# Dense down products as one f32 product each, operands unsplit, with three evictions per batch on ScalarE

## The edit

The hidden rows are written once, as f32, into one of four rooms (`hid`); the down weights are loaded as they are (`wdown`); the down product is one f32 matmul. The high and low parts of hidden rows and down weights are gone, so 20 weight pieces are split instead of 24. ScalarE, not VectorE, evicts both copies of the transposed tokens (`xT2`) and the transposed routing weights (`wT`).

```diff
-        ws0 = sb("ws0", [P, 3, 2, CHUNK], F32R)
+        ws0 = sb("ws0", [P, 2, 2, CHUNK], F32R)
+        wdown = sb("wdown", [P, CHUNK])
+        hid = sb("hid", [P, HID_ROOMS, GT])            # HID_ROOMS = 4
 ...
 # GpSimd, per unit
-                if n < LOW_ON_DVE:
-                    pool.wait_ge(hi_ready, n + 1)
-                    nc.gpsimd.tensor_tensor(hs(n)[:, 1, :], h32[:, n % 2, :], hs(n)[:, 0, :].bitcast(F32),
-                                            ALU.subtract).then_inc(lo_ready, 1)
-                    if wi < 24 and n % 2 == 1:
+                if wi < SPLITS and n % 2 == 1:         # SPLITS = 20
 ...
 # ScalarE
+                elif name == "xT2":
+                    act.wait_ge(misc_full, misc_index(task) + 1)
+                    nc.scalar.copy(xs[:, 0, S * b:S * (b + 1)], m[:, 0:S])
+                    nc.scalar.copy(cls32[:, b % 2, :], m[:, 0:S]).then_inc(cls_ready, 1)
+                elif name == "wT":
+                    if b >= 2:
+                        act.wait_ge(route_out[b - 2], 16)
+                    evict(task, wT[0:E_ROUTED, b % 2, :], m[0:E_ROUTED, 0:S])
 ...
+                if s == 3 * PAIRS + 2:
+                    nc.scalar.dma_start(wdown[:, :], experts[:, 2, :]).then_inc(in_wdown, 16)
-                if s % 3 == 2 and 1 <= s // 3 <= 12:
+                if s % 3 == 2 and 1 <= s // 3 <= 8:
                     split_weights(s // 3 - 1)
-            def hidden_high(n):
-                act.wait_ge(hidden_ready, n + 1)
-                if n >= 3:
-                    act.wait_ge(y_done, n - 2)
-                nc.scalar.copy(hs(n)[:, 0, :], h32[:, n % 2, :]).then_inc(hi_ready, 1)
 ...
 # VectorE
                 elif name == "xT2":
-                    then(nc.vector.tensor_copy(cls32[:, b % 2, :], m[:, 0:S]))
-                    then(nc.vector.tensor_copy(xs[:, 0, cols], m[:, 0:S]))
+                    dve.wait_ge(cls_ready, b + 1)
 ...
-                elif name == "wT":
-                    nc.vector.tensor_copy(wT[0:E_ROUTED, b % 2, :], m[0:E_ROUTED, 0:S]).then_inc(misc_dve, 1)
 ...
-                if n >= 2:
-                    dve.wait_ge(lo_ready, n - 1)
-                nc.vector.tensor_tensor(h32[:, n % 2, :], sg[:, n % 2, :], gate_bank(n),
+                if n >= HID_ROOMS:
+                    dve.wait_ge(y_done, n - HID_ROOMS + 1)
+                nc.vector.tensor_tensor(hid[:, n % HID_ROOMS, :], sg[:, n % 2, :], gate_bank(n),
                                         ALU.mult).then_inc(hidden_ready, 1)
 ...
 # TensorE, down(n)
-                pe.wait_ge(hi_ready, n + 1)
-                if n < LOW_ON_DVE:
-                    pe.wait_ge(lo_ready, n + 1)
-                else:
-                    pe.wait_ge(last_lo_ready, n - LOW_ON_DVE + 1)
+                pe.wait_ge(hidden_ready, n + 1)
 ...
-                split3(psum[:, 5, :], ws0[:, 2, 0, cols], ws0[:, 2, 1, cols], hs(n)[:, 0, :], hs(n)[:, 1, :],
-                       u == 0, u == UNITS - 1).then_inc(y_done, 1)
+                    pe.wait_ge(in_wdown, 16)
+                mm(psum[:, 5, :], wdown[:, P * u:P * (u + 1)], hid[:, n % HID_ROOMS, :], u == 0, u == UNITS - 1).then_inc(y_done, 1)
```

More of the change, by code:

```diff
@@ L55 @@
 N_DENSE = GROUPS * UNITS
-LOW_ON_DVE = N_DENSE - 1
+HID_ROOMS = 4
+SPLITS = 20
 HID = CHUNK // E1
@@ L61 @@
 EXPERT_W = UP_W + DOWN_W
-LATE_ROOMS = 18
 SM = {}
@@ L93 @@
     "xT": "act", "qproj": "dve", "kproj": "dve", "vproj": "dve", "maxT": "dve", "ctx0": "dve",
-    "ctx1": "dve", "ctxT": "act", "oproj": "dve", "xT2": "dve", "logits": "dve", "wT": "dve", "yT": "dve",
+    "ctx1": "dve", "ctxT": "act", "oproj": "dve", "xT2": "dve", "logits": "dve", "wT": "act", "yT": "dve",
     "k1proj": "act", "xT3": "act", "q1": "act", "s1": "act", "s1_": "act", "pT": "act", "pT_": "dve", "pv1": "act",
@@ L298, in build @@
         ones_rows = sem("ones_rows")
-        in_raw = [sem(f"in_raw{i}") for i in range(12)]
+        in_raw = [sem(f"in_raw{i}") for i in range(SPLITS // 2)]
+        in_wdown = sem("in_wdown")
         scratch_k = [sem(f"scratch_k{b}") for b in range(B)]
@@ L321, in build @@
             sem(n) for n in ("hidden_ready", "up_read", "nm1_ready", "dve_consts", "qk_ready", "x4_ready"))
-        last_lo_ready, csum_done = sem("last_lo_ready"), sem("csum_done")
+        csum_done, cls_ready = sem("csum_done"), sem("cls_ready")
         rw_ready, skip_normed, rms_ready, shift_ready = (
             sem(n) for n in ("rw_ready", "skip_normed", "rms_ready", "shift_ready"))
[L326 to L330, removed]
+        rstd_ready, qks_ready, pool_consts, wsplit, acc4_ready = (
+            sem(n) for n in ("rstd_ready", "qks_ready", "pool_consts", "wsplit", "acc4_ready"))
+        exps_done, pv_evicted, act_exp_rt, silu_ready, y_evicted, whi_ready, xsq_done, qhi_ready = (
+            sem(n) for n in ("exps_done", "pv_evicted", "act_exp_rt", "silu_ready", "y_evicted",
                              "whi_ready", "xsq_done", "qhi_ready"))
@@ L334, in build @@
             sem(n) for n in ("notfull_done", "scores_max", "scores_exp", "pv_done", "gates_done", "ups_done", "y_done"))
[L336 to L343, removed]
         def gate_bank(n):
@@ L458, in route_batch @@
             def route_batch(b):
-                sp.wait_ge(misc_dve, misc_reads(("wT", b)))
+                sp.wait_ge(misc_act, misc_reads(("wT", b)))
                 sp.dma_start(route[:, S * b:S * (b + 1)], wT[0:E_ROUTED, b % 2, :]).then_inc(route_out[b], 16)
@@ L553, in split_weights @@
                 pool.wait_ge(whi_ready, i + 1)
-                ws = ws0[:, c, :, 512 * q:512 * (q + 1)] if c < 3 else we[:, :, 512 * (i - 12):512 * (i - 11)]
+                ws = ws0[:, c, :, 512 * q:512 * (q + 1)] if c < 2 else we[:, :, 512 * (i - 8):512 * (i - 7)]
                 src = raw[:, (i // 2) % 2, 512 * (q % 2):512 * (q % 2 + 1)]
@@ L572, in _ @@
                         inv_sqrt(ln_index(1, b), ln_index(1, b) % 2)
-                if s % 3 == 2 and s > 2 and wi < 12:
+                if s % 3 == 2 and s > 2 and wi < 8:
                     split_weights(wi)
@@ L590, in late_task @@
                     if b == 0:
-                        pool.wait_ge(wsplit, 24)
+                        pool.wait_ge(wsplit, SPLITS)
                     else:
@@ L618, in _ @@
                         late_task(name, b)
-                if n < LOW_ON_DVE:
-                    pool.wait_ge(hi_ready, n + 1)
-                    nc.gpsimd.tensor_tensor(hs(n)[:, 1, :], h32[:, n % 2, :], hs(n)[:, 0, :].bitcast(F32),
-                                            ALU.subtract).then_inc(lo_ready, 1)
-                    if wi < 24 and n % 2 == 1:
-                        split_weights(wi)
-                        wi += 1
+                if wi < SPLITS and n % 2 == 1:
+                    split_weights(wi)
+                    wi += 1
             for name, b in unit_tasks(N_DENSE, 0):
@@ L650, in split_weights @@
                     act.wait_ge(in_raw[i // 2], 16)
-                if q % 2 == 0 and 2 <= i < 22:
+                if q % 2 == 0 and 2 <= i < SPLITS - 2:
                     act.wait_ge(wsplit, i)
@@ L655, in split_weights @@
                     nc.scalar.dma_start(raw[:, k % 2, :],
-                                        experts[:, k // 2, 1024 * (k % 2):1024 * (k % 2 + 1)]).then_inc(in_raw[k], 16)
-                if i == 12:
+                                        experts[:, k // 2 if k < 4 else k // 2 + 1, 1024 * (k % 2):1024 * (k % 2 + 1)]
+                                        ).then_inc(in_raw[k], 16)
+                if i == 8:
                     act.wait_ge(scores_exp, A_SLOTS)
-                if i == 23:
-                    act.wait_ge(y_done, LATE_ROOMS)
-                ws = ws0[:, c, :, 512 * q:512 * (q + 1)] if c < 3 else we[:, :, 512 * (i - 12):512 * (i - 11)]
+                ws = ws0[:, c, :, 512 * q:512 * (q + 1)] if c < 2 else we[:, :, 512 * (i - 8):512 * (i - 7)]
                 src = raw[:, (i // 2) % 2, 512 * (q % 2):512 * (q % 2 + 1)]
@@ L759, in _ @@
                         nc.scalar.dma_start(raw[:, k, :], experts[:, 0, 1024 * k:1024 * (k + 1)]).then_inc(in_raw[k], 16)
-                if s % 3 == 2 and 1 <= s // 3 <= 12:
+                if s == 3 * PAIRS + 2:
+                    nc.scalar.dma_start(wdown[:, :], experts[:, 2, :]).then_inc(in_wdown, 16)
+                if s % 3 == 2 and 1 <= s // 3 <= 8:
                     split_weights(s // 3 - 1)
-            def hidden_high(n):
-                act.wait_ge(hidden_ready, n + 1)
-                if n >= 3:
-                    act.wait_ge(y_done, n - 2)
-                nc.scalar.copy(hs(n)[:, 0, :], h32[:, n % 2, :]).then_inc(hi_ready, 1)
-            wi = 12
+            wi = 8
             for n in range(N_DENSE):
@@ L773, in _ @@
                 nc.scalar.activation(gate_bank(n), gate_bank(n), ACT.Silu).then_inc(silu_ready, 1)
-                if wi < 24 and n % 2 == 1:
+                if wi < SPLITS and n % 2 == 1:
```

(21 more changed lines are left out.)

## The computation

```python
logits = x @ classifier_weight.T
scores = jax.nn.softmax(logits, axis=-1)
_, topk_idx = jax.lax.top_k(scores + e_score_correction_bias[None, :], 6)
topk_w = jnp.take_along_axis(scores, topk_idx, axis=1) * 2.5
w_full = jnp.zeros((T, 40)).at[jnp.arange(T)[:, None], topk_idx].add(topk_w)
out = x * w_full[:, 32:].sum(axis=-1, keepdims=True)
for e in range(32):                                  # a scan
    gate, up = jnp.split(x @ Wgu[e].T, 2, axis=-1)   # 64 each
    out += w_full[:, e:e+1] * (jax.nn.silu(gate) * up @ Wd[e].T)
```

## The kernel as it stood

| what | value |
|---|---|
| time, median of 3 | 333.4 us (332.12 to 335.96) |
| the profiled execution | 333.55 us, its span 331.7 us |
| TensorE / VectorE / ScalarE / GpSimd busy | 260.5 / 211.3 / 138.2 / 134.5 us |
| mean granted TensorE clock | 0.863 of full speed |
| from 133 to 241 us: TensorE / VectorE / ScalarE / GpSimd busy | 89.12 / 81.31 / 59.31 / 62.90 us |
| L621, low parts on GpSimd, those in `parts` | 21 of 1287 ns |
| L768, high parts on ScalarE, those in `parts` | 22 of 614 ns |

### Profiler output for the unedited kernel

The page is one execution under the profiler, slowest core; times in us unless marked ns, Lnnn a source line. Parts: engine busy times, 40 slices in busy tenths (PEclk is TensorE's granted clock), DMA queues, the critical chain, the costliest instruction groups (busy, mean ns, idle before and its releaser), DMA issues.

```text
span 331.7 us, 4561 instructions
## 1 busy us (share of the span) xinstructions
PE 260.5 (79%) x1435; PEld 169.8 (51%) x1448; DVE 211.3 (64%) x532; ACT 138.2 (42%) x256; POOL 134.5 (41%) x139
## 2 busy tenths in 40 slices
PE   3547899999999989896978979996339779647961
PEld 2323454345444444574746766884214558535841
DVE  5825686566678745699795696578642387543761
ACT  1111003545445577645656656744105624213430
POOL 6256023204111222057567785446440063741443
PEclk9955557999999999999999997999856967965995
DMA  7797915607420211367457734220041000340000
GB/s 211 214 148 199 151 28 138 117 5 187 65 67 2 66 40 56 115 187 209 119 176 212 233 101 144 96 89 25 16 161 67 2 5 13 100 162 0 20 11 3
DMA packets 19030, 32.83 MB, mean 99 GB/s; under 512 B 3456, under 2 KB 11208, under 8 KB 18144
## 3 DMA queue, kind: packets, MB, share of 16 engines
q1 hardware_dynamic: 16192, 24.65, 28.9%
q10 hardware_dynamic: 1728, 6.29, 6.4%
q0 software_dynamic: 1088, 1.61, 1.5%
HBM read 28.64 MB, written 7.73 MB: 110 GB/s over the span
## 4 chain that ended last, share of the span: by engine, by line
PE 44%; DVE 24%; issue 9%; DMA 7%; POOL 7%; ACT 5%; SPq 2%; ACTq 0%; DVEq 0%; POOLq 0%
PE psum L1196 37%; DMA big<-qk_scratch 4%; DMA qk_scratch<-parts 3%; POOL parts L621 3%; DVE early L1138 2%; DVE early L1132 2%; DVE negmax L1114 2%; DVE xn L1001 2%; PE psum L1474 1%; POOL big L556 1%; PE psum L1307 1%; DVE stats L833 1%; DMA late<-ctx_t 1%; PE psum L1239 1%; ACT L773 1%
## 5 line engine op out<-in xcount | busy, mean ns | idle before, releaser
L1196 PE MATMUL psum<-xs,ws 128*128 128x512 f32 x204 | 55.6, 409 | 1.0 <-DVE early L1132 1.0
L1114 DVE TENSOR_REDUCE negmax<-psum 128x4 f32<-128x1024 f32 x32 | 39.1, 1222 | 22.0 <-PE psum L1196 22.0
L740 ACT ACTIVATE early<-psum 128x1024 f32<-128x1024 f32 x32 | 32.7, 1023 | 31.7 <-PE psum L1196 31.6
L1196 PEld LDWEIGHTS psum<-xs,ws 128*128 128x128 f32 x204 | 38.1, 192 | 11.3 <-DVE early L1132 2.0
L1196 PE MATMUL psum<-maskb,id 128*128 128x512 bf16 x115 | 40.6, 430 | 3.4 <-DVE negmax L1114 1.9
L1196 PEld LDWEIGHTS psum<-big 32*128 32x128 f32 (+1 forms) x256 | 21.4, 207 | 38.1 <-issue 30.9
L1196 PE MATMUL psum<-big 32*128 32x256 f32 (+1 forms) x256 | 35.7, 360 | 5.8 <-DMA big<-qk_scratch 5.8
L621 POOL TENSOR_TENSOR parts<-early,parts 128x512 fp32r<-128x512 f32 x21 | 26.9, 1287 | 30.3 <-ACT parts L768 30.3
L1196 PE MATMUL psum<-big,ws 128*128 (+1 forms) x124 | 26.7, 349 | 5.8 <-DVE ws L1167 3.8
L556 POOL TENSOR_TENSOR ws<-late,ws 128x512 fp32r<-128x512 f32 x12 | 15.3, 1272 | 34.8 <-ACT ws L665 34.7
L1138 DVE TENSOR_TENSOR early<-early,psum 128x512 f32<-128x512 f32 x32 | 22.0, 687 | 9.2 <-POOL parts L621 4.3
(11 more groups left out here) (223 smaller groups left out, 468.7 us busy)
## 6 DMA issues: line engine op xcount, KB each, us to landing
late<-experts ACTq DMA_DIRECT2D x12, 512.0 KB, 4.3
late<-route SPq DMA_DIRECT2D x44, 128.0 KB, 3.0
big<-qk_scratch SPq DMA_DIRECT2D x24, 128.0 KB
row_blocks<-fill SPq DMA_DIRECT2D x22, 132.0 KB, 2.9
early<-route SPq DMA_DIRECT2D x20, 128.0 KB, 3.1
qk_scratch<-parts SPq DMA_DIRECT2D x16, 128.0 KB, 2.8
big<-qk_scratch SPq DMA_DIRECT2D x16, 64.0 KB
early<-row_blocks SPq DMA_DIRECT2D x1, 924.0 KB, 6.1
```

Of the source, the lines that this page charges most:

```text
L740: nc.scalar.activation(probs[:, t % 4, :, :, :], psum[:, b_bank(t):b_bank(t) + 2, :].rearrange("p r (k q) -> p r k q", k=QT), ACT.Exp).the ...
L1114: nc.vector.tensor_reduce(negmax[:, b % 2, :, :].rearrange("p t (r j) -> p r t j", r=2)[:, :, :, j], psum[:, bank:bank + 2, :].rearrange(" ...
L1196: return nc.tensor.matmul(o, w, r, start=start, stop=stop, skip_group_check=True)
```

## Measured

New time over old: 0.976, so faster.

The kernel with the change takes 325.89 us (median) against 333.21 us before. The ratio is 0.976 with a 95% interval of 0.971 to 0.981, so about 8 us of 333 (6 to 10) are gained. The profiled execution of the changed kernel took 323.29 us, with a span of 321.4 us.

The account below looks back on a forecast made before the run. Dense units bound in turn by VectorE (routing), GpSimd (low parts, weight splits), TensorE, finally a dependent chain through the norms. Terms +3 -2 -2 -3 -2 -1 = -7 us gave 326.5 us, range 319 to 334.

Parts of the forecast that it names:

- TensorE loses, +3 us: Dense units: a plain f32 product adds 0.07 to 0.25 us per unit, 2 to 8 us, about half where TensorE bounds.
- The stretching of VectorE, -5 us: VectorE operations beside GpSimd's subtractions: 2 us back on group 0's four normalizations, 3 us over two batches' routing.
- 2 us more for the subtractions on the chain: GpSimd subtractions standing on the chain, 2.49 us just before the row copy at 223 us, go: -2 us.
- The evictions, -2 us: Two copies and the wT eviction leave VectorE, about 1.3 us a batch: 2 us gained while VectorE bounds.
- Less waiting for the low parts, -1 us: Around 172 to 189 us, where GpSimd's low parts and weight splits bound, less waiting for low parts gives 1 us.

## Afterwards

### Why the prediction was right, and which of its terms were off

The change gains 8 us (ratio 0.976, 0.971 to 0.981), and 326.5 us had been forecast for a measured 325.89. The main cause is shown: GpSimd's subtractions for the low parts of the hidden rows made VectorE stand still in operations that work in SBUF alone. When 31 such subtractions, whose results nobody waits for, were given back to the changed kernel, it took 332.47 us against 333.71 for the kernel before. When they (and a 32nd on VectorE) were taken out of the kernel before, together with the waits for their results and with all else left in place, it took 323.90 us against 332.39. Most of the gain lies between the start of the dense units and the end of the routing beside them: 33.5 us before, with VectorE busy for 29.54, and 27.8 us with the f32 product as the only change, with VectorE busy for 24.00 in as many instructions.

The forecast had this mechanism, as the largest of its gains. That its sum of -7 us came so close is in part luck, as one term gave nearly twice what was counted and others gave less or cannot be told apart.

- **TensorE loses, +3 us.** The forecast took 0.77 to 0.95 us for a plain f32 product against 0.70 for three passes, 2 to 8 us over 32 units, half of which was counted. Start to start the product takes 0.86 us, and a whole unit 0.13 to 0.17 us more than before, 4.2 to 5.4 us over 32 units. What this costs the kernel is not settled: with three passes put back into the changed kernel it took 327.88 us, no faster than 325.89, while the kernel before without subtractions, which keeps the three passes, had the lowest median of all. The Trainium skill, FP8 and Floating Point Precision, section "TensorE Precision Notes", says that a true f32 product takes four passes through the array; the trace comes near that, 0.86 us against 0.24 for one pass.
- **The stretching of VectorE, -5 us, with 2 us more for the subtractions on the chain.** The mechanism was right, and the two terms are one: the 2.49 us of subtraction in front of the row copy of group 0 were no wait for a result but the copy standing still, 3.05 us before and 1.12 after, so 1.9 us. Between 120 and 240 us the four normalizations of group 0 fall from 1068 to 824 ns each, the four batch normalizations from 878 to 344, the row copies from 821 to 345, one routing sum from 608 to 243; the other routing sum rises from 243 to 525, as a weight split now runs beside it. Over all operations that are touched, VectorE's busy time falls by about 9 us, part of it off the chain. Two sizes were off. The normalizations of group 0 were to give 2 us and gave 1.0 (4.05 to 3.06 us), because two weight splits run beside them now. The routing was to give 3 us, and the stretch that it fills fell by 5.7 us with the f32 product alone (33.5 to 27.8).
- **The evictions, -2 us.** Alone, on the kernel before, they measured 0.9947 of 333.71, which is 1.8 us (0 to 3.5); on top of the f32 product they add no more than the runs can tell apart, 326.52 to 325.89 us.
- **Left out:** in the profiled execution the dense units begin earlier, with the first silu table load at 135.53 us instead of 137.23. The shorter normalization of a batch just ahead of it (1.55 us beside a weight split before, 0.60 after) does not explain this: the statistics that it needs already start 1.48 us earlier (127.67 us for 129.15), and with the f32 product alone, where it takes 0.60 us too, the table load came at 137.53 us. What does is open.
- **Less waiting for the low parts, -1 us.** The wait was there. In the kernel before, around 172 to 189 us, VectorE and TensorE stood idle until a low part was ready (idle time and its end in brackets):

```profile
179.76 0.69 DVE L1138 TENSOR_TENSOR early<-early,psum 128x512 f32<-128x512 f32 x1 [2.24 <-POOL parts L621]
189.00 0.69 DVE L1138 TENSOR_TENSOR early<-early,psum 128x512 f32<-128x512 f32 x1 [2.04 <-POOL parts L621]
```

```profile
179.77 0.94 PE L1196 MATMUL psum<-parts,ws 128*128 128x512 f32 x3 [1.15 <-POOL parts L621]
```

These waits are gone, but no gain from that is seen, and this term of the forecast was not borne out: from the end of the routing to the statistics of group 0 the changed kernel takes 22.0 us against 21.8 before, and 21.2 with the idle subtractions that nobody waits for. With three passes kept and the subtractions and their waits gone, the same part took 20.0 us. That the longer f32 product uses up what the waits set free is likely, as TensorE is busy for all of the 22.0 us, but no run shows it: with three passes in the changed kernel this part took 23.3 us.

How the two engines shut each other out is seen where the same operations stand beside different neighbours. VectorE's two operations on 128x80 with both inputs in SBUF took 1.35 and 1.20 us beside GpSimd's subtractions, which read SBUF, and 0.24 us each beside a fill of the same length, which only writes it. An operation with one SBUF input took 1.26 us beside the fill, against 0.20 alone. The products that read one input from PSUM took 0.69 us wherever they stood. With 31 fills in place of the idle subtractions the kernel took 328.48 us against 332.39, a ratio of 0.987 (0.977 to 0.997) where it was 1.003 (0.998 to 1.007) with the subtractions and 0.976 with neither: by these ratios the fills cost a little under half of what the subtractions cost. The Trainium skill, SBUF — State Buffer, section "SBUF: two separate sides", calls the shared port pair an exclusive lock that blocks a two-input operation only against a GpSimd operation that reads; the rows with two inputs in SBUF agree with it, 1.35 us against 0.24.

GpSimd's queue did not hold up the normalization of group 0: its first factor operation starts 0.08 us after the statistics that it needs, before (193.01 us, the statistics ending at 192.93) as after (185.52, ending at 185.44).

After the change another wait shows in the chain, at the boundary of the two groups (start us, us, what):

```profile
166.71 5.30 DMA route<-wT
...
172.55 3.16 DMA late<-route
...
177.01 5.01 DMA late<-route
```

The pieces are the transfers of the routing rows, which VectorE waits for there, while TensorE is busy for 29.44 of the 30 us from 170 to 200 us. No run tried what that wait is worth.

### What to carry to other kernels

Before work is put on GpSimd because that engine is idle, look at what VectorE does in the same microseconds: an operation of 0.24 us on SBUF alone lasted 1.35 us beside a GpSimd operation of 1.28 us, and 31 of them cost 8 us of 333 even where nobody waited for their results. In a chain of waits, a GpSimd piece in front of a VectorE piece can be such a standstill and not a dependency; lay the two timelines side by side and see whether the VectorE operation starts just after the GpSimd operation and ends just after its end. The f32 product that made the subtractions needless added 0.13 to 0.17 us of TensorE time per unit, and the kernel still gained.

### What the runs showed of the hardware

A fill on GpSimd (128x1480 f32, 1.33 us) leaves VectorE's operations on 128x80 with two inputs in SBUF at 0.24 us and stretches one with a single input from 0.20 to 1.26 us; a subtraction (128x512 f32, 1.28 us) stretches both, to 1.35 and 1.23 us. A VectorE copy of 12 columns, 0.17 us elsewhere, took 1.60 us beside the end of a subtraction and a fill. The price of a f32 product of 128x128 by 512 columns was 0.86 us from start to start at a granted clock of 1.00, against 0.24 us for one float32r pass.
